# The second unit's projections issued behind the first unit's, ahead of the first scores

**Profiler page.** One profiled execution on the slowest core, in us unless ns is written; L12 is line 12 of the kernel. 1 busy time (PEld: TensorE's weight loads), 2 busy tenths in 40 slices (PEclk: granted clock), 3 DMA queues, 4 the chain that ended last, 5 costly groups with the idle time before them and its releaser, 6 DMA issues. The chain is left out here.

```text
span 3605.7 us, 59059 instructions
## 1 busy us (share of the span) xinstructions
PE 3270.9 (91%) x22219; PEld 2135.1 (59%) x22219; DVE 1727.3 (48%) x4974; ACT 1663.4 (46%) x3876; POOL 476.8 (13%) x512
## 2 busy tenths in 40 slices
PE   5989898969999999989999999997899998699995
PEld 4666666646666666665666666664555554366663
DVE  6565666556666667744445545444334343000003
ACT  4555646436767665545455554443333423122220
POOL 4030301021111121200000000000013122211110
PEclk9989898989999999999999999999899999799997
DMA  2111110131212122132011101001212000221214
GB/s 70 44 38 43 38 43 26 57 103 48 54 49 52 46 55 51 48 106 61 16 38 41 40 30 40 16 27 53 75 24 36 12 18 7 96 73 37 79 43 152
DMA packets 155161, 178.95 MB, mean 50 GB/s; under 512 B 32425, under 2 KB 128724, under 8 KB 153344
## 3 DMA queue, kind: packets, MB, share of 16 engines
q1 hardware_dynamic: 145152, 166.63, 15.8%
q0 software_dynamic: 9728, 8.55, 0.9%
HBM read 88.19 MB, written 58.95 MB: 41 GB/s over the span
## 5 line engine op out<-in xcount | busy, mean ns | idle before, releaser
L1271 ACT ACTIVATE E<-sm,nm 128x256 f32<-128x256 f32 (+1 forms) x512 | 240.3, 472 | 248.2 <-DVE nm L1209 243.3
L1356 PE MATMUL psR<-zT,wqk 128*128 128x512 f32 x512 | 252.2, 617 | 1.6 <-ACTq L1252 1.6
L2249 POOL DMA_INDIRECT disp_dram<-x,put x64 | 62.9, 983 | 1390.9 <-DVE put L2380 1372.0
L588 ACT ACTIVATE E<-psA 128x1024 f32<-128x1024 f32 x176 | 179.4, 1024 | 81.2 <-PE psA L711 39.8
L1209 DVE CUSTOM_DVE_ANT_0 sm<-psS,mask 128x256 f32<-128x256 f32 (+1 forms) x512 | 169.5, 387 | 64.6 <-PE psS L1373 42.2
L1569 PE MATMUL psR<-uT,wkv 128*128 128x384 f32 x512 | 188.3, 497 | 2.3 <-ACT wkv L1729 2.3
L1575 PE MATMUL psR<-wkv,uT 128*128 128x512 f32 x384 | 181.7, 603 | 0.0
L1156 POOL TENSOR_TENSOR rot<-prod 128x512 f32<-128x512 f32 x64 | 81.5, 1273 | 650.9 <-DVEq L1186 650.9
L1943 ACT COPY eT<-psT 128x384 f32<-128x384 f32 x256 | 109.9, 482 | 104.9 <-PE psT L2000 104.8
L1933 ACT ACTIVATE E<-psS,nm 128x129 f32<-128x129 f32 (+1 forms) x256 | 104.3, 420 | 108.2 <-DVE nm L1874 108.2
L1373 PE MATMUL psS<-qk 64*128 64x256 f32 (+1 forms) x1024 | 132.3, 377 | 20.1 <-DMA qk<-rot 18.7
(11 more groups left out here) (404 smaller groups left out, 7047.1 us busy)
## 6 DMA issues: line engine op xcount, KB each, us to landing
qk<-rot SPq DMA_DIRECT2D x512, 64.0 KB, 2.0
h<-h_dram SPq DMA_DIRECT2D x24, 512.0 KB, 4.8
disp_dram<-zeros SPq DMA_DIRECT2D x8, 1024.0 KB, 7.0
x<-x_dram SPq DMA_DIRECT2D x16, 512.0 KB, 4.5
slot_dram<-zeros SPq DMA_DIRECT2D x8, 1024.0 KB, 7.8
w_first<-ew_dram SPq DMA_DIRECT2D x8, 1024.0 KB, 6.7
xd<-disp_dram SPq DMA_DIRECT2D x8, 1024.0 KB, 4.8
w<-ew_dram SPq DMA_DIRECT2D x8, 1024.0 KB, 8.5
```

The costliest lines, as they stand in the source:

```text
L588: nc.scalar.activation(EX[k][:, i % 2, :], psA[:, :, :].rearrange("p q n -> p (q n)"), ACT.Exp, scale=HD ** -0.5).then_inc(w.exp_done, 1)
L1271: last = nc.scalar.activation(E[:, k, q, 2 * P - w:], sm[:, k, q, 2 * P - w:], ACT.Exp, bias=nm[:, k, q:q + 1], scale=-1.0, accum_out=rs[: ...
L1356: last = nc.tensor.matmul(ps, w, zT[:, b % 2, c, :], start=(c == 0), stop=(c == 1))
```

**Timings so far.**

| what | us |
|---|---|
| median of three runs | 3607.87 (3607.17 to 3610.75) |
| the profiled execution, its own time | 3607.51 |
| its span in the profile | 3605.7 |
| TensorE busy in the span | 3270.9 (91%) |
| VectorE busy | 1727.3 (48%) |
| ScalarE busy | 1663.4 (46%) |
| mean granted TensorE clock | 0.956 of full |
| first scores of the block start | 757.6 |
| last scores of the block start | 1577.8 |

**Computes.**

```python
def local_mha(x, ln_g, ln_b, w_qkv, w_lo):          # x: [8, 512, 256], HEADS = 16, DIM_HEAD = 64, W = 128
    xn = (x - mu) / jnp.sqrt(var + 1e-05) * ln_g + ln_b
    q, k, v = jnp.split(xn @ w_qkv.T, 3, axis=-1)   # then split into heads
    q = q * cos + rotate_half(q) * sin
    k = k * cos + rotate_half(k) * sin
    bq, bk, bv = win(q), look_around(win(k)), look_around(win(v))
    sim = jnp.einsum('bhnqd,bhnkd->bhnqk', bq, bk) * DIM_HEAD ** (-0.5)
    attn = jax.nn.softmax(jnp.where(allow[None, None], sim, NEG), axis=-1)
    out = jnp.einsum('bhnqk,bhnkd->bhnqd', attn, bv)
    return out.transpose(...).reshape(b, n, INNER) @ w_lo.T
```

**Patch.** The six fills of unit 1 leave steps 0 to 2 and stand behind those of unit 0, ahead of step 0. All later units keep their place. The readers on VectorE and ScalarE follow the same tables, and so does the order of the ring.

```diff
         early, late = {}, {}
         early[-1] = [("z", 0, 0), ("z", 0, 1), ("c", 0), ("c", 1)] + [(k, 0, h) for k in "qkv" for h in range(2)]
-        for u in range(1, UNITS):
+        early[-1] += [(k, 1, h) for k in "qkv" for h in range(2)]
+        for u in range(2, UNITS):
             for i, k in enumerate("qkv"):
                 early[NT * (u - 1) + i], late[NT * (u - 1) + i] = [(k, u, 0)], [(k, u, 1)]
```

**Predicted.** It took unit 0's stretch to be bound by the arrival of unit 1's q and k: 5.1 us sooner, less half a microsecond for late start and clock, about 4.6 us net, 3607.9 to 3603.3 us, between 3601.3 and 3606.3.

**Outcome.** The edit hardly moved the run time (-0.18%).

| | before | after |
|---|---|---|
| median (us) | 3607.4 (3604.5 to 3612.68, 13 runs) | 3601.9 (3593.9 to 3608.71, 13 runs) |
| ratio to before | | 0.9982, interval 0.9974 to 0.9990 |
| the profiled execution, its own time | 3607.51 | 3602.28 |
| its span in the profile | 3605.7 | 3600.5 |
| TensorE busy | 3270.9 | 3271.9 |

The kernel is 0.18% faster, about 6.5 us (3.6 to 9.4) by the ratio. In the two traces the changed block is 7.7 us shorter, and the rest of the kernel happens to be 2.5 us longer (5.2 us less span in all).

The account below looks back on a forecast made before the run.

Parts of the forecast that it names:

- within 0.2%: Whole kernel: the time after stays within 0.2% (7.2 us) of the time before, chance 0.90; slower, chance 0.03.
- The projections outlast the idle 9.15 us: Ahead of unit 0's first scores: unit 1's projections, some 10.7 us, overrun TensorE's gap; first scores about 1.5 us late.
- Steps 0 to 3, thin without projections, don't shrink to TensorE's remaining work: Unit 0: a step still runs from masking through exponentials to normalising, 4.24 us; step 3 normalised near 777.5.
- The arrival gains 5.1 us: End of unit 0: unit 1's q and k arrive earlier, its scores start near 777.0, 5.1 us sooner than 782.05.
- Half a microsecond off: Taken off the gain for the late first scores and a TensorE clock perhaps low for longer after thinner steps.
- The way to the other side: Unit 1: TensorE's clock stays low, costing more than 5 us; kernel ends near 3609; slower had chance 0.03.
- A gain over 0.2%: Whole kernel: a gain over 7.2 us would need the queue's order to change too, chance 0.07.

**Why the prediction was right about the arrival and wrong about the clock.**

The forecast was a gain of 4.6 us (0.13%) to 3603.3 us, and "within 0.2%" as by far the likeliest outcome. Measured were 3601.9 us and a ratio of 0.9982 (0.9974 to 0.9990). The time lay within the stated range of 3601.3 to 3606.3, and the ratio within 0.2%, though its interval reaches beyond. The gain by the ratio, 6.5 us (3.6 to 9.4), is larger than forecast and clear of zero. All places below are distances from the first of the 16 DMAs that move unit 0's q and k (`rot`) into `qk`.

**The main cause** is that the next unit's q and k reach the scores sooner. In the traces unit 1's first scores came 4.5 us sooner (at 35.96 us before, at 31.47 after). With all of TensorE's work left in its new place and only k's moves held back, the scores came at 35.84 us again and the kernel took 1.0003 (0.9994 to 1.0012) of the time before. With q and k alone issued early they came at 31.06 us, and with v alone at 35.22 us.

- *The projections outlast the idle 9.15 us, and the first scores start about 1.5 us late.* Right: 10.5 us of work filled the wait and the scores came 1.6 us later. The exponentials' table load, 1.28 us, had been hidden in the wait and now follows the last eviction of v. The Trainium skill puts the load itself at about 1283 ns (ScalarE: Activation LUTs, What ACT_TABLE_LOAD costs); the trace agrees.
- *Steps 0 to 3, thin without projections, don't shrink to TensorE's remaining work; step 3 would be normalised near 777.5 on the time axis of the trace before, which is 31.4 us.* Right. Masking to normalising took 4.06 us in step 3 (775.55 to 779.61), and the end, 32.01 us behind the first move, was 0.6 us later than forecast.
- *The arrival gains 5.1 us, because unit 1's moves then stand behind the router's loads.* Right in kind, 0.6 us too large: the loads came to their end at 20.0 us and not at 19.3.
- *Half a microsecond off, for the late start and a clock that may be low for longer.* **This is the step that failed, and its sign was wrong.** The late start cost unit 1's scores nothing: with q and k alone issued early the first scores started on time, and unit 1's came 0.4 us sooner, as did the start of their moves. The clock gave time instead of taking it. The forecast took the 3.36 us of the first projection of unit 2, right behind unit 1's first scores, as the price of a thin stretch, and asked whether it would rise. In the traces it went with the wait of 2.70 us right before it. The change cuts that wait to 1.92 us, and the projection took 1.99 us: 1.6 us gained by the next step's scores. The kernel before with nothing but v's second half moved into that wait showed the same 1.6 us in its trace, with the arrival unmoved; its timed runs are too coarse to show so little (0.9994, interval 0.9985 to 1.0003).
- Another 1.7 us of the two traces stand at unit 2's first scores (step 8), where the projection behind them took 3.59 us before and 1.98 after. The wait ahead of it is 1.83 us before and 1.82 after, so the change did not shorten it, and it is not shown that the change earned this part. Of the six traces with this wait (before, the change, and four variants), two had the low clock behind it, so it may be chance between two executions. Without it the change does 4.5 + 1.6 = 6.1 us, which agrees with the 6.5 us of the timed runs.
- *The way to the other side: the clock stays low well into unit 1, and a unit at that level costs more than 5 us.* It did fall to 0.50 in the thin steps (765.0 to 770.0 after), where the scores of step 2 took 2.08 us in place of 1.13. But VectorE was busy with row statistics until about 771.6 and masked them only then, and the clock was back at 1.00 by step 3. No cost of it can be seen.
- *A gain over 0.2% would need the queue's order to change too.* The order alone does not bring it. With unit 1's moves issued ahead of the router's loads, the scores came at 29.54 us without waiting, but the kernel stood at 0.9981 (0.9972 to 0.9990), no faster than with the change alone. ScalarE's table loads for a square root and back to the exponential hold the first exponential behind these scores at 34.68 us in both.

**What to carry to other kernels.**

When an engine stands idle ahead of the first unit and again ahead of the second, ask what the second wait is for: here work moved into the first gap paid only where it fed that arrival, and v's 3.6 us moved alone gave nothing that can be measured (0.9998, interval 0.9989 to 1.0007). Follow the moved result through every queue that it passes. GpSimd was done 11.7 us sooner, and the sync queue's order let through 4.5. With the queue freed as well, ScalarE's table loads came next. Price a TensorE wait as its length plus what the clock behind it costs; in these traces shortening one from 2.70 to 1.92 us was worth 1.6 us on top of the earlier arrival.

**What the runs showed of the hardware.**

- **Which waits the clock fell behind.** Behind waits of 2.70, 3.03 and 6.32 us ahead of a unit's first scores, over the traces of before, after and five variants, the first projection took 3.36 to 3.78 us. Of two waits of 2.25 and 2.29 us one did so (3.21), of six of 1.82 or 1.83 us at step 8 two (3.59 and 3.57), of those of 1.92 us and shorter seen at step 4 none. One dip put the next scores off by 1.6 or 1.7 us in four cases, and by 2.35 and 2.8 us behind the waits of 6.32 and 3.03 us. The Trainium skill (TensorE: Matmul & The Clock Gate, What's actually happening) says that the gate's timing does not restart with the kernel, so that the number of slow matmuls varies from run to run. The traces are in line with it: the wait of 1.82 or 1.83 us at step 8 had the low clock behind it in two of six. With one trace of each kernel they don't show whether one and the same kernel differs from run to run.
- **The clock falls late, and not always at the same distance.** Before, TensorE's first wait began at 748.48; the granted clock was 0.99 up to 752.5 and 0.50 behind it. With only v of the second unit issued early the wait began at 755.22, 5.20 us ahead of the first scores, and the clock was 1.00 up to 760 and 0.57 in the stretch in which the scores had begun. Its rows by stretch (PE, PEld, DVE, ACT and POOL busy, granted clock, DMA share, GB/s):

```profile
757.50:760.00 2.50, 0.00 (x0) 0.00 (x0) 0.00 (x0) 0.00 (x0) 0.00 (x0) 1.00 0.45 105
760.00:762.50 2.50, 2.08 (x9) 1.43 (x10) 0.80 (x7) 0.47 (x3) 0.00 (x0) 0.57 0.72 226
```

- **Two table loads stand between a row's square root and the next exponential.** Each took 1.28 us in every trace, and where nothing else held the activation behind it, that started 1.29 or 1.30 us after the load did. In the kernel after, the pair put step 4's first exponential 1.5 us behind the end of its masking (780.76 to 782.28).
- **The spread.** The 13 runs after lie between 3593.9 and 3608.71 us. A difference of one run in this kernel says nothing below some 10 us; distances from a near mark in the traces settled what the timed ratios left open.
